# A graph network kernel: thirteen chunks of nodes by dense counts instead of twelve from layer 1 on

### What is the reference?

```python
h = jnp.maximum(x @ enc_w1.T + enc_b1, 0.0) @ enc_w2.T + enc_b2     # x: layer-normed, relu
def step(h, w):                                                     # 5 layers
    m = h @ w
    agg = jax.ops.segment_sum(m[src], dst, num_segments=n_nodes)
    gi = agg @ gru_wih.T + gru_bih
    gh = h @ gru_whh.T + gru_bhh
    r = sigmoid(ir + hr); z = sigmoid(iz + hz); n = tanh(i_n + r * h_n)
    return (1.0 - z) * n + z * h
out = sigmoid(relu(relu(h) @ dec_w1.T + dec_b1) @ dec_w2.T + dec_b2)
return x + out
```

### Which lines change?

From layer 1 on, chunk 12 is dense too: 13 strips and gathered chunks 13 to 24. Strip 0 stands on TensorE in front of the layer's gathered groups, strips 1 to 11 beside gathered chunks 13 to 23, and strip 12 in pieces between the last four groups. The counts of chunk 12 are built beside the last four groups of layer 0's first stage (`EARLY` keeps that stage at 12 chunks). Strip 0 takes the portions of `parts` in another order (`LEAD_PORTIONS`), and SyncE reloads the portions in an order to match. The other engines' programs follow the same order and are cut here; where the diff shows `layers`, before had the same body in `strips`.

```diff
-DENSE_CHUNKS = 12
-PAIRS = DENSE_CHUNKS
-
+DENSE_CHUNKS = 13
+PAIRS = LAST - DENSE_CHUNKS
+
+EARLY = 12
 FIRST_PAIRS = 6
 FIRST_STRIPS = (7, 8, 9, 10, 11, 6)
 PIECE = 7
 PIECES = BLOCKS // PIECE
 UNITS = ((0, 4), (4, 7))
+
+
+LEAD_PORTIONS = ((0, 2, 3, 4, 5, 6, 1), (0, 1, 2, 4, 5, 6, 3))
...
@@ -148,24 +153,26 @@
         self.number = number
         self.layer = max(0, number - 1)
         self.building, self.first_strips = number == 0, number == 1
-        first = (0, 0) if self.first_strips else (DENSE_CHUNKS - 1, STEPS - 1)
+        self.c0 = EARLY if self.building else 0 if self.first_strips else DENSE_CHUNKS
+        first = (0, 0) if self.first_strips else (self.c0 - 1, STEPS - 1)
         end = (FIRST_PAIRS, 0) if self.first_strips else (LAST, TAIL_GROUPS - 1)
-        self.c0 = 0 if self.first_strips else DENSE_CHUNKS
-        self.pairs = FIRST_PAIRS if self.first_strips else PAIRS
+        self.n_strips = 0 if self.building else FIRST_PAIRS if self.first_strips else DENSE_CHUNKS
         self.groups = [divmod(g, STEPS) for g in range(first[0] * STEPS + first[1], end[0] * STEPS + end[1] + 1)]
...
-        self.moves = FIRST_PAIRS + 1 if self.first_strips else LAST - DENSE_CHUNKS
-        self.old_loads = (FIRST_PAIRS, FIRST_PAIRS) if self.first_strips else (DENSE_CHUNKS + 1, 0 if self.building else PAIRS)
+        self.moves = FIRST_PAIRS + 1 if self.first_strips else LAST - self.c0
+
+        self.old_loads = ((EARLY + 1, 0) if self.building else (FIRST_PAIRS, FIRST_PAIRS) if self.first_strips
+                          else (DENSE_CHUNKS, PAIRS + 1))
...
         if self.layer == 0:
-            if chunk >= DENSE_CHUNKS:
-                return chunk - DENSE_CHUNKS
+            if chunk >= EARLY:
+                return chunk - EARLY
             return self.v + (2 * FIRST_STRIPS.index(chunk) if chunk in FIRST_STRIPS else 2 * chunk + 1)
-        return 2 * chunk if chunk < DENSE_CHUNKS else LAST if chunk == LAST else 2 * (chunk - DENSE_CHUNKS) + 1
+        if chunk >= DENSE_CHUNKS:
+            return 2 * (chunk - DENSE_CHUNKS) + (1 if chunk == LAST else 2)
+        return LAST if chunk == DENSE_CHUNKS - 1 else max(0, 2 * chunk - 1)
 
     def piece(self, i, p):
 
-        return (i + self.strips) * PIECES + p
+        if self.number > 1 and isinstance(i, int) and i == 0:
+            return 2 * LEAD_PORTIONS[min(1, self.layer - 1)][p // 2] + p % 2
+        return p
...
                         if q == 2 and not first:
-                            new_table(0, v, None, i + (DENSE_CHUNKS - 1), J)
+                            new_table(0, v, None, i + (EARLY - 1), J)
 
                 sp.wait_ge(state_stored, 16 * CHUNKS)
                 sp.wait_ge(keys_out, KEY_BANKS)
                 iteration(0)
                 load_portion(0, QUARTERS, LAST)
-                with sp.Fori(1, DENSE_CHUNKS) as i:
+                with sp.Fori(1, EARLY) as i:
                     iteration(i)
+                v = k.v + EARLY - 1
+                for q in range(QUARTERS - 1):
+                    store_quarter(EARLY, q)
+                new_state(0, v, None, LAST - 1, J)
+                load_old(LAST, LAST_J, 0, v)
+                store_quarter(EARLY, QUARTERS - 1)
+                new_table(0, v, None, LAST - 1, J)
                 for u in range(2):
                     sp.wait_ge(counts_stored[u], 16 * QUARTERS // 2 * DENSE_CHUNKS)
                 for p in range(2):
                     load_piece(Stage(1), 0, p)
                 for portion in range(QUARTERS + 1, PORTIONS):
                     load_portion(0, portion, LAST)
-                v = k.v + DENSE_CHUNKS - 1
-                new_state(0, v, None, LAST - 1, J)
-                load_old(LAST, LAST_J, 0, v)
-                new_table(0, v, None, LAST - 1, J)
+
+            def next_portion(k, portion):
...
+            def layers(k):
+                layer, c0 = k.layer, k.c0
+                last_layer = layer == LAYERS - 1
+
+                def iteration(i):
...
+                                load_old(i + (c0 - 1), J, 1, v - 1 if has_gathered else k.v - 1)
                             if has_gathered:
                                 new_table(layer, v - 1, n - 1, i + (c0 - 2), J)
-                        if s == 4 and not (first and k.first_strips):
-                            if not first:
-                                new_state(layer, v, n, k.strip_chunk(i - 1), J)
-                            load_old(k.strip_chunk(i), J, 0, v if not first else k.v - 1)
-                        if s == 5 and not first:
-                            new_table(layer, v, n, k.strip_chunk(i - 1), J)
-                        if s == 6 and first and k.first_strips:
-                            new_state(layer, k.v - 1, None, LAST, LAST_J)
-                            load_old(k.strip_chunk(0), J, 0, k.v - 1)
-                            new_table(layer, k.v - 1, None, LAST, LAST_J)
-                        if last:
-                            for portion, at in ((0, 3), (2, 4), (4, 5), (3, 6), (5, 7)) if k.first_strips else ((0, 1), (1, 3), (4, 6), (2, 6), (5, 7)):
-                                if at == s:
-                                    next_portion(portion)
-
-                if layer > 1:
-
-                    load_portion(layer, PORTIONS - 1, LAST)
-                if k.first_strips:
-                    for i in range(pairs):
-                        iteration(i)
-                else:
-                    iteration(0)
-                    iteration(1)
-                    with sp.Fori(2, pairs - 1) as i:
-                        iteration(i)
-                    iteration(pairs - 1)
-
-                d = pairs - 1
-                v, n = k.v + 2 * d, 2 * d
-                new_state(layer, v - 1, n - 1, c0 + d - 1, J)
-                load_old(c0 + d, J, 1, v - 1)
-                new_table(layer, v - 1, n - 1, c0 + d - 1, J)
-                new_state(layer, v, n, k.strip_chunk(d), J)
-                if k.first_strips:
-                    next_portion(PORTIONS - 1)
-                else:
-                    load_old(LAST, LAST_J, 0, v)
-                new_table(layer, v, n, k.strip_chunk(d), J)
-                if not k.first_strips:
-                    next_portion(3)
-                new_state(layer, v + 1, n + 1, c0 + d, J)
-                new_table(layer, v + 1, n + 1, c0 + d, J)
-                if k.first_strips:
-                    next_portion(1)
-                else:
-                    new_state(layer, v + 2, n + 2, LAST, LAST_J)
-                    new_table(layer, v + 2, n + 2, LAST, LAST_J)
+                        if s == 4:
+                            new_state(layer, v, n, i, J)
+                            load_old(i + 1, J, 0, v)
+                        if s == 5:
+                            new_table(layer, v, n, i, J)
+
+                load_old(0, J, 0, k.v - 1)
+                for p in range(PIECES):
+                    if p + 2 < PIECES:
+                        load_piece(k, 0, p + 2)
+                    else:
+                        load_piece(k, 1, p + 2 - PIECES)
+                    if p == 1 and layer > 1:
+
...
+                        for portion in LEAD_PORTIONS[1][-2:]:
+                            load_portion(layer, portion, LAST)
+                iteration(0)
+                iteration(1)
+                with sp.Fori(2, PAIRS) as i:
+                    iteration(i)
+
+                d = PAIRS
+                v, n = k.v + 2 * d - 1, 2 * d - 1
+                load_piece(k, d + 1, 2)
+                new_state(layer, v - 1, n - 1, c0 + d - 2, J)
+                load_piece(k, d + 1, 3)
+                load_old(c0 + d - 1, J, 1, v - 1)
+                new_table(layer, v - 1, n - 1, c0 + d - 2, J)
+                load_piece(k, d + 1, 4)
+                load_piece(k, d + 1, 5)
+                new_state(layer, v, n, d, J)
+                load_old(d + 1, J, 0, v)
+                load_piece(k, d + 1, 6)
+                load_piece(k, d + 1, 7)
+                load_piece(k, d + 1, 8)
+                new_table(layer, v, n, d, J)
+                load_piece(k, d + 1, 9)
+                next_portion(k, 0)
+                new_state(layer, v + 1, n + 1, c0 + d - 1, J)
+                load_old(LAST, LAST_J, 1, v + 1)
+                load_piece(k, d + 1, 10)
+                load_piece(k, d + 1, 11)
+                new_table(layer, v + 1, n + 1, c0 + d - 1, J)
+                for p in range(12, PIECES):
+                    load_piece(k, d + 1, p)
+                next_portion(k, 1)
+                if not last_layer:
+                    for p in range(2):
+                        load_piece(Stage(k.number + 1), 0, p)
+                new_state(layer, v + 2, n + 2, LAST, LAST_J)
+                new_table(layer, v + 2, n + 2, LAST, LAST_J)
+                for portion in LEAD_PORTIONS[1][2:-2]:
+                    next_portion(k, portion)
+                new_state(layer, v + 3, n + 3, d + 1, J)
```

(217 more changed lines are left out.)

554 lines of the change are left out of this document (307 added, 247 removed).

### What does the profiler show before the change?

The page is one execution under the profiler, slowest core; times in us unless marked ns, Lnnn a source line. Parts: engine busy times, 40 slices in busy tenths (PEclk is TensorE's granted clock), DMA queues, the critical chain, the costliest instruction groups (busy, mean ns, idle before and its releaser), DMA issues.

```text
span 5939.5 us, 80296 instructions
## 1 busy us (share of the span) xinstructions
PE 4773.0 (80%) x20751; PEld 3473.4 (58%) x20751; DVE 2516.6 (42%) x7258; ACT 3497.0 (59%) x3014; POOL 4297.0 (72%) x4449
## 2 busy tenths in 40 slices
PE   5566666668887888888788888778888877898987
PEld 3233333346665666666566666556666655666665
DVE  7688888833332333333233333323333332333333
ACT  3466666645655666664566666456566655666665
POOL 2677777767757777776777777677777767777776
PEclk9788888879998999998899999889999998999999
DMA  5655555566776776678666776866666676666665
GB/s 186 221 191 184 186 189 190 186 208 202 213 250 185 211 210 209 208 210 258 186 208 210 208 211 208 254 187 208 211 204 211 210 249 188 203 203 202 203 203 163
DMA packets 812853, 1221.67 MB, mean 206 GB/s; under 512 B 91553, under 2 KB 630562, under 8 KB 806530
## 3 DMA queue, kind: packets, MB, share of 16 engines
q1 hardware_dynamic: 599744, 637.66, 35.2%
q0 software_dynamic: 212496, 580.28, 32.0%
q10 hardware_dynamic: 434, 1.81, 0.1%
HBM read 1039.55 MB, written 179.83 MB: 205 GB/s over the span
## 4 chain that ended last, share of the span: by engine, by line
POOL 64%; issue 22%; PE 6%; DMA 3%; DVE 2%; ACT 1%; SPq 1%; POOLq 1%; DVEq 0%; ACTq 0%
POOL messages L746 64%; DMA messages<-table,src_stage 2%; PE four_ps L1759 1%; PE agg_ps L1630 1%; PE four_ps L1575 1%; DMA h_old<-states 1%; DMA raw<-adjacency 1%; DVE gate_r L1106 0%; SPq L481 0%; ACT counts L937 0%; PE r_ps L1646 0%; PE four_ps L1701 0%; PE z_ps L1646 0%; PE r_ps L1650 0%; POOLq L137 0%
## 5 line engine op out<-in xcount | busy, mean ns | idle before, releaser
L746 POOL DMA_INDIRECT messages<-table,src_stage x4407 | 4265.0, 968 | 1556.4 <-issue 1368.0
L1759 PE MATMUL four_ps<-counts,parts 128*128 128x512 f32 x10584 | 2685.6, 409 | 137.7 <-ACT counts L937 135.9
L937 ACT ACTIVATE counts<-raw 128x2048 fp32r<-128x2048 uint8 x1512 | 2457.9, 1688 | 381.6 <-PE four_ps L1759 187.4
L1759 PEld LDWEIGHTS four_ps<-counts,parts 128*128 128x128 f32 x10584 | 2025.0, 194 | 697.3 <-issue 289.9
L1205 DVE TENSOR_TENSOR selection<-agg_ps,dst_stage 128x1024 fp32r<-128x1024 bf16 (+1 forms) x554 | 674.1, 1217 | 2553.8 <-PE agg_ps L1637 2552.1
L1630 PE MATMUL agg_ps<-messages,selection 128*128 128x256 f32 x4407 | 763.0, 321 | 619.5 <-DMA messages<-table,src_stage 570.5
L1630 PEld LDWEIGHTS agg_ps<-messages,selection 128*128 128x128 f32 x4407 | 645.2, 212 | 719.5 <-DMA messages<-table,src_stage 293.3
L899 ACT ACTIVATE room<-four_ps 128x784 uint8<-128x784 f32 x768 | 589.2, 821 | 345.0 <-PE four_ps L1701 340.5
L1701 PE MATMUL four_ps<-room 128*128 128x392 bf16 x1536 | 422.8, 387 | 268.9 <-ACT room L899 131.1
L1339 DVE TENSOR_SCALAR room<-room 128x392 bf16<-128x392 f16 x1536 | 504.8, 329 | 65.4 <-PE four_ps L1701 52.2
L853 ACT ACTIVATE gate_r<-r_ps,b_rz 128x512 f32<-128x512 f32 (+1 forms) x125 | 84.8, 679 | 630.5 <-PE r_ps L1650 609.7
(11 more groups left out here) (175 smaller groups left out, 2552.4 us busy)
## 6 DMA issues: line engine op xcount, KB each, us to landing
raw<-adjacency SPq DMA_DIRECT2D x756, 448.0 KB
adjacency<-room SPq DMA_DIRECT2D x48, 1568.0 KB, 6.0
messages<-table,src_stage POOLq DMA_INDIRECT x4407
parts<-table SPq DMA_DIRECT2D x35, 1792.0 KB, 11.9
table<-table_stage SPq DMA_DIRECT2D x108, 512.0 KB, 3.0
h_old<-states SPq DMA_DIRECT2D x120, 256.0 KB, 5.1
states<-h_new SPq DMA_DIRECT2D x108, 256.0 KB, 3.2
table<-room SPq DMA_DIRECT2D x12, 512.0 KB, 3.0
```

Of the source, the lines that this page charges most:

```text
L746: nc.gpsimd.indirect_dma_start(messages[:, slot, t, :, :].rearrange("p i f -> p (i f)").bitcast(F32), None, table[k.layer % 2], bass.Indir ...
L937: nc.scalar.activation(to, of, ACT.Copy).then_inc(expanded, 1)
L1759: last = mm(strip_ps, parts[:, block, half, :], counts[:, p % 2, a + at, :], start=(block == 0 and half == 0), stop=(block == BLOCKS - 1 a ...
```

### How fast was the old version?

| | before |
|---|---|
| median of 3 runs (lowest to highest) | 5954.38 us (5945.83 to 5955.58) |
| profiled execution, its own time | 5941.3 us |
| span of the profile | 5939.5 us, 80296 instructions |
| TensorE matmul (PE) busy | 4773.0 us (80%) |
| TensorE weight load (PEld) busy | 3473.4 us (58%) |
| VectorE (DVE) busy | 2516.6 us (42%) |
| ScalarE (ACT) busy | 3497.0 us (59%) |
| GpSimd (POOL) busy | 4297.0 us (72%) |
| DMA | 1221.67 MB, mean 206 GB/s |
| the chain of work that ended last | POOL 64%, issue 22%, PE 6%, DMA 3%, DVE 2%, ACT 1%, SP queue 1% |
| mean granted TensorE clock | 0.917 |

### Faster or slower?

The kernel now needs 0.76% more time.

| | before | after |
|---|---|---|
| median (lowest to highest), 8 runs each | 5954.35 us (5945.83 to 5961.69) | 5997.85 us (5991.79 to 6011.22) |
| ratio to before, 95% interval | | 1.0076 [1.0065, 1.0087] |
| span of the profile | 5939.5 us | 5996.2 us |
| PE busy | 4773.0 us | 4893.6 us |
| ACT busy | 3497.0 us | 3701.3 us |

The groups of the page that answer to the earlier trace rows. The columns are as there: busy us, mean ns of one, idle before and its releaser.

What follows compares the result with a forecast made beforehand. The prediction took GpSimd's gathers to set the pace from layer 1 on. Gathers saved, borders, front stalls and layer 0 summed as -323 + 172 + 68 + 33 = -50 us, giving 5905 us, range 5845 to 5975 us.

Steps and rivals of the forecast that it cites:

- GpSimd sets the pace and 64 gathers fewer in each of four layers save 323 us: Layers 1 to 4: GpSimd's gathers, about 1.26 us each, set the pace; removing 64 per layer saves 4 x 81 = 323 us.
- the next layer starts 43 us later: Layer borders: strip 12 keeps TensorE busy, then gates, table and store follow; about 43 us each, 4 x 43 = 172 us back.
- The same 43 us for the last layer: End of the last layer: counted like a border, about 43 us, as one of the four in 4 x 43 = 172 us.
- The front strip stalls GpSimd by about 17 us: Start of four layers: strip 0 takes 50 us against 40 us of gathers, with reloads competing; stall costs 4 x 17 = 68 us.
- Layer 0, 30 to 35 us for one more chunk's counts: Layer 0: one more chunk's counts keep VectorE near 50 of its 70 us per 80 us; 30 to 35 us more.
- The strongest way to slower: Four borders: late `parts` portions and lower TensorE clock (0.66) add 20 us each, about 5985 us; slower overall had chance 0.20.

### Why was the prediction wrong?

It forecast 5905 us (5845 to 5975), 50 us less than before; 5997.85 us was measured, 43.5 us more. The main cause: the strip beside a layer's last four groups lengthens the step from one layer to the next (GpSimd's rest between two layers' gathers, the border) and the end of the kernel by 248 us in all: three borders from 28 to 86 us, the end from 27 to 101 us. The forecast had 172 us there. With the front strip (79 us) and layer 0 (44 us) this is more than the 314 us that the saved gathers bring. By the two profiles, which differ by 57 us, the forecast's sum lies 107 us too low: 76 us at the borders and the end, 11 at the front strip, 11 in layer 0, and 9 that the gathers brought less.

- **GpSimd sets the pace and 64 gathers fewer in each of four layers save 323 us: right.** The gathers of the four layers take 313.7 us less without their stalls.
- **TensorE has 73 us of work beside the last chunk's gathers and is busy until 85 us after the first of them, then come 18 to 20 us of gates, table and store, and the next layer starts 43 us later; four times 43 is 172 us: this is the step that failed.** The borders grew by 58 us and the end by 75 us. The path was the right one, and its terms were too small. At the first border the strip's sum stood 96 us after that gather. TensorE spent 10 of them on the end of the strip before and was busy 71 us with the work that was put at 73. It waited 15 us, 7 of them for ScalarE's conversions. The forecast left 12 us beside its 73, where 25 were needed. Then 23.5 us passed in place of 18 to 20.
- **What sets that stretch, by the runs.** When 140 of the strip's 196 matmuls were left out, 35 us of the kernel's time came back, and TensorE then waited 18 of 76 us for conversions. With a quarter to a third of its conversions kept, 17 us came back, and TensorE was still busy 72 of 85 us. With loads, conversions and matmuls all small, 130 us came back, and the borders were 57 us. So no engine's work sets it alone: by these runs ScalarE's path stands behind TensorE's, about 10 us shorter. Half of the added border, 28 to 29 us, is the strip's work. Of the 29 us that then remain, 20 to 22 are the gates, the table and the store of the added strip, which have to follow its last matmul (19 us in the changed kernel); 8 us stand in front of them, and how they divide between the matmuls that were left in and the longer order no run shows.
- **The same 43 us for the last layer: wrong.** It cost 75 us. The strip's sum stood 80 us after the last gather, where it stood 62 us after it at the first border. There the decoder's steps stand between the pieces, and ScalarE waits 5.6, 5.3 and 6.6 us for loads that SyncE issues behind output stores. With ScalarE issuing those loads the end of one profile was 13 us shorter, but the timed runs show no gain, so this is a part at most. The rest of the 32 us stays open.
- **The front strip stalls GpSimd by about 17 us, four times 68 us: right.** 19 to 21 us, 79 us in all. The prediction named both its length of 50 us and the competing reloads. With 140 of its matmuls left out the stall stayed at 18.5 us; with the reloads of the parts cut to a seventh it fell to 11 to 14 us, and the whole kernel was 51 us faster. The reloads cost time at the border too, a term that the prediction did not have: without most of them the last store of the table was followed by the first gather after 4.1 us and not 8.8, and the stretch from the last chunk's table to that gather took 16 us and not 23.
- **Layer 0, 30 to 35 us for one more chunk's counts: 11 us low.** GpSimd's wait there went from 13.0 to 56.7 us, with VectorE busy 44.5 of 57 us. The figures that the prediction names for it, 50 us of VectorE's work and 40 us that stood there before, do not by themselves give 30 to 35. No run took this part away; it is read from the two traces alone.
- **The strongest way to slower** was put as late portions of the parts and a lower clock, 20 us more at each of four borders, 5985 us. That number came near, for the most part by luck. The reloads do cost, about 7 us at the front strip and 6 us at the border of a layer, but the stall was 3 us above the forecast and not 20. The clock explains little of the borders: it was granted at 0.94 in the tail of 86 us and 0.86 in the 24 us behind it, and when it stood at 0.50 beside the first 32 gathers (with most of the front strip's matmuls left out) the stall did not grow.

The Trainium skill's page "PSUM — Partial Sum Buffer", section "Engine vs sequencer instructions", says that ScalarE, VectorE and GpSimd take their queues strictly in order and that TensorE's matmuls start in program order. The tail agrees: ScalarE's conversion at 2818.71, behind the gates of another chunk, starts only after the 3.56 us wait for those gates, and in that tail of 86 us TensorE waits 7.1 us for conversions.

### What carries over to other kernels?

Work moved from the engine that sets the pace to one with slack is free only beside that engine's work; here 64 gathers a layer (78 us) were traded for a strip in a place where for the most part no gathers run (24 of its 86 us at the first border). Price such a place by its chain: start with what the fullest engine still has to finish there, add its busy time, then its waits for other engines, and then what must still follow the last of the added work. When taking away one engine's share there gives little and taking away all gives much, no engine is the limit alone, and the next path is nearly as long: here 86 us fell to 76 and 85 with one engine's share gone, and to 56 with all of them small.

### What did the runs show of the hardware?

TensorE's granted clock followed the work that it was left. In the tail it was 0.94 of 2.4 GHz with all matmuls and 0.77 when 140 of 196 were left out; in the front strip, 0.79 with all and 0.50, which is 1.2 GHz, with 56 of 196. An experiment that thins matmuls thus also slows those that stay: in the tail the strip's 196 matmuls had 51.5 us of busy time, 0.26 us each, and the 56 that stayed had 24.4 us, 0.44 us each. The tail itself became only 10 us shorter, for TensorE then waited for conversions. The Trainium skill's page "TensorE: Matmul & The Clock Gate", section "What's actually happening", describes the throttled state as the default and activity as what releases it; both pairs agree with that direction.
